# Last part of a cross attention in three steps of four chunks, two norm columns beside the tokens, and a split end

## The edit

1. The gain and offset of the first norm travel as two more columns of the tokens' transfer (`x_in`, 130 columns in place of 128) and leave `cols`. `cols` (now 27 columns) is loaded from SyncE's queue behind `mask_k`, and first waited for in the second norm.
2. The last part of the second cross attention goes in three steps of four chunks in place of four of three. The first two parts keep their four steps of three.
3. The last step's exponential is two instructions, three chunks and then one.
4. The copies of the last output are made one by ScalarE and one by VectorE, in place of both by ScalarE, and two filler matmuls in place of four stand ahead of the last `pick_pe`.

```diff
+LAST_CHUNKS = 4
+TOTAL_STEPS = 2 * STEPS + NC // LAST_CHUNKS
...
-        x, xb = sb("x", [128, D]), sb("xb", [128, D])
+        x_in, xb = sb("x_in", [128, D + 2]), sb("xb", [128, D])
+        x = x_in[:, 0:D]
...
-            sp.dma_start(x[:, :], a["x"]).then_inc(sem("x_in"), 16)
+            sp.dma_start(x_in[:, :], a["x"]).then_inc(sem("x_in"), 16)
             sp.dma_start(sa_wq[:, :], a["sa_wq"]).then_inc(sem("sa_wq_in"), 16)
             sp.dma_start(sa_wk[:, :], a["sa_wk"]).then_inc(sem("sa_wk_in"), 16)
             sp.dma_start(sa_wv[:, :], a["sa_wv"]).then_inc(sem("sa_wv_in"), 16)
             sp.dma_start(mask_k[:, :, :], a["mask_k"]).then_inc(sem("mask_k_in"), 16)
+            sp.dma_start(cols[:, :], a["cols"]).then_inc(sem("cols_in"), 16)
...
             act.dma_start(ident[:, :], a["ident"]).then_inc(sem("ident_in"), 16)
-            act.dma_start(cols[:, :], a["cols"]).then_inc(sem("cols_in"), 16)
...
-            if n == "ln0":
+            if n == "ln1":
                 dve.wait_ge(*upto("cols_in", 16))
...
+        def step(p):
+
+            u = min(p // STEPS, B)
+            chunks = STEP_CHUNKS if u < B else LAST_CHUNKS
+            return u, (p - u * STEPS) * chunks, chunks
+
         def exp_step_act(act, p):
 
-            u = p // STEPS
-            cols_ = STEP_CHUNKS * TILE_HEADS[u] * S
+            u, first, chunks = step(p)
+            cols_ = chunks * TILE_HEADS[u] * S
             act.wait_ge(*upto("ca1.s", p + 1))
             if p >= 2:
                 act.wait_ge(*upto("ca1.pv", p - 1))
-            act.activation(pT_step[p % 2][:, 0:ROW_TILES * cols_].rearrange("p (k r x) -> p r k x", k=STEP_CHUNKS, r=ROW_TILES),
-                           ps[0:KP, SCORE_BANK:SCORE_BANK + ROW_TILES, 0:cols_].rearrange("p r (k x) -> p r k x", k=STEP_CHUNKS),
-                           ACT.Exp, scale=scale1).then_inc(sem("ca1.p"), 1)
+            to = pT_step[p % 2][:, 0:ROW_TILES * cols_].rearrange("p (k r x) -> p r k x", k=chunks, r=ROW_TILES)
+            src = ps[0:KP, SCORE_BANK:SCORE_BANK + ROW_TILES, 0:cols_].rearrange("p r (k x) -> p r k x", k=chunks)
+            if p < TOTAL_STEPS - 1:
+                act.activation(to, src, ACT.Exp, scale=scale1).then_inc(sem("ca1.p"), 1)
+                return
+            act.activation(to[:, :, 0:chunks - 1], src[:, :, 0:chunks - 1], ACT.Exp, scale=scale1).then_inc(sem("ca1.p"), 1)
+            act.activation(to[:, :, chunks - 1], src[:, :, chunks - 1], ACT.Exp, scale=scale1).then_inc(sem("last_p"), 1)
...
             for c in chunks:
+                if u == B and c == NC - 1:
+                    pe.wait_ge(*upto("last_p", 1))
                 for t in range(4):
...
+            last_output(act, act.copy, 0, "ca1.o")
+
+        def last_output(eng, copy, b, signal):
+            eng.wait_ge(*upto("ca1.pv", TOTAL_STEPS))
+            eng.wait_ge(*upto("o_zero", 1))
+            copy(o_sb[half(b), 4:6, b, 0:S], ps[half(b), VALUE_SUMS[B], 0:QT].rearrange("p (h s) -> p h s", s=S)
+                 ).then_inc(sem(signal), 1)
...
-            pe.wait_ge(*upto("ca1.o", (2, 4)[e]))
+            pe.wait_ge(*upto("ca1.o", 2 + e))
+            if e == 1:
+                pe.wait_ge(*upto("last_o", 1))
...
-            for p in range(PARTS * STEPS):
-                u, s = p // STEPS, p % STEPS
+            for p in range(TOTAL_STEPS):
                 scores1_step_pe(pe, p)
...
                 if p == PICKS_AT:
                     pick_pe(pe, 0)
-            value_step_pe(pe, PARTS * STEPS - 1)
-            keep_clock_pe(pe, 3, 4)
+            value_step_pe(pe, TOTAL_STEPS - 1)
+            keep_clock_pe(pe, 3, 2)
             pick_pe(pe, 1)
...
             picked_dve(dve, 0)
+            last_output(dve, dve.tensor_copy, 1, "last_o")
             picked_dve(dve, 1)
...
-            ln_dve(dve, "ln0", v(0, "ln1_g"), v(0, "ln1_b"))
+            ln_dve(dve, "ln0", x_in[:, D:D + 1], x_in[:, D + 1:D + 2])
```

More of the change, by code:

```diff
@@ L89 @@
 TURN_BANKS = (5, 5, 2, 4)
-COLS = [("L0_xattn_ln1_g", 1), ("L0_xattn_ln1_b", 1), ("L0_xattn_ln2_g", 1), ("L0_xattn_ln2_b", 1),
+COLS = [("L0_xattn_ln2_g", 1), ("L0_xattn_ln2_b", 1),
         ("L0_xattn_ln3_g", 1), ("L0_xattn_ln3_b", 1), ("L0_xattn_ff_b1", 2 * FB),
@@ L672, in value_step_pe @@
         def value_step_pe(pe, n):
-            u, first = n // STEPS, n % STEPS * STEP_CHUNKS
-            chunks, bank = range(first, first + STEP_CHUNKS), VALUE_SUMS[u]
+            u, first, count = step(n)
+            chunks, bank = range(first, first + count), VALUE_SUMS[u]
             pe.wait_ge(*upto("ca1.p", n + 1))
@@ L708, in output1_act @@
         def output1_act(act, u):
-            act.wait_ge(*upto("ca1.pv", STEPS * (u + 1)))
             if u < B:
+                act.wait_ge(*upto("ca1.pv", STEPS * (u + 1)))
                 act.copy(o_sb[:, 0:4, u, 0:S], ps[:, VALUE_SUMS[u], 0:2 * QT].rearrange("p (h s) -> p h s", s=S)
@@ L1165, in scores1_step_pe @@
         def scores1_step_pe(pe, p):
-            u, c = p // STEPS, p % STEPS * STEP_CHUNKS
+            u, c, chunks = step(p)
             width = TILE_HEADS[u] * S
@@ L1177, in scores1_step_pe @@
                 pe.wait_ge(*upto("ca1.p", p))
-            for k in range(STEP_CHUNKS):
+            for k in range(chunks):
                 keys = slice((c + k) * KP, (c + k + 1) * KP)
@@ L1770, in laid_out @@
         own = {
-            "x": np.concatenate([w("x")[mine], w("x")[mine, 2 * S - SLOT:S]], axis=1).reshape(B * SLOT, D),
+            "x": np.concatenate([np.concatenate([w("x")[mine], w("x")[mine, 2 * S - SLOT:S]], axis=1).reshape(B * SLOT, D),
+                                 w("L0_xattn_ln1_g")[:, None], w("L0_xattn_ln1_b")[:, None]], axis=1),
             "ctx": np.pad(np.concatenate([w("ctx_768")[mine], extra], axis=2).reshape(B, KP, NC, CA),
```

## What the kernel has to compute

```python
# layer 0, first lines: S = 56 tokens, D_MODEL = 128, 16 heads of 64
h = _layernorm(x, ln1_g, ln1_b)          # normalised, * g + b
x = _attention(h, h, sa_wq, sa_wk, sa_wv, sa_wo, sa_bo) + x
...
# layer 1, cross attention: 16 heads of 8, 1500 context rows
h = _layernorm(x, ln2_w, ln2_b)
q = (h @ q_w + q_b).reshape(B, T, H, HD).transpose(0, 2, 1, 3)
k = (enc @ k_w + k_b).reshape(B, S, H, HD).transpose(0, 2, 1, 3)
v = (enc @ v_w + v_b).reshape(B, S, H, HD).transpose(0, 2, 1, 3)
attn = jnp.einsum('bhtd,bhsd->bhts', q, k) * scale
attn = jnp.where(enc_mask[:, None, None, :], neg, attn)
attn = jax.nn.softmax(attn, axis=-1)
ca = jnp.einsum('bhts,bhsd->bhtd', attn, v).transpose(0, 2, 1, 3).reshape(B, T, C)
x = x + ca @ out_w + out_b
```

## Baseline

| | us |
|---|---|
| Device time, median of 3 runs | 206.58 (206.38 to 206.78) |
| Device time of the profiled execution | 206.5 |
| Span of its slowest core (core 7) | 204.7 |
| Spans of the other cores | 202.1 to 203.9 |
| TensorE busy | 186.8 (91% of the span) |
| VectorE, ScalarE, GpSimd busy | 113.5, 113.7, 60.1 |
| Granted TensorE clock, mean of each core | 0.999 to 1.000 |

### Its profile

The page is one execution under the profiler, slowest core; times in us unless marked ns, Lnnn a source line. Parts: engine busy times, 40 slices in busy tenths (PEclk is TensorE's granted clock), DMA queues, the critical chain, the costliest instruction groups (busy, mean ns, idle before and its releaser), DMA issues.

```text
span 204.7 us, 4113 instructions; the slowest of 8 cores (202.1 to 204.7 us)
## 1 busy us (share of the span) xinstructions
PE 186.8 (91%) x1698; PEld 152.7 (75%) x1698; DVE 113.5 (55%) x216; ACT 113.7 (56%) x190; POOL 60.1 (29%) x78
## 2 busy tenths in 40 slices
PE   0498979989999999999999999999999999998894
PEld 0395968768888878888887799688676767776794
DVE  4128865978866747574223235734997894750031
ACT  2025655658778778578797466442313446555522
POOL 7701037896314422422256054121400000000010
PEclk9999999999999999999999999999999999999999
DMA  5999791000000000000000000000000000000000
GB/s 89 302 288 315 221 267 70 2 5 0 2 0 3 0 0 0 3 0 0 0 0 5 0 0 0 3 0 3 2 0 0 3 3 0 3 3 3 3 0 13
DMA packets 3458, 8.25 MB, mean 40 GB/s; under 512 B 784, under 2 KB 1296, under 8 KB 3440
## 3 DMA queue, kind: packets, MB, share of 16 engines
q1 hardware_dynamic: 3152, 7.91, 13.3%
q10 hardware_dynamic: 288, 0.08, 0.2%
HBM read 7.92 MB, written 0.07 MB: 39 GB/s over the span
## 4 chain that ended last, share of the span: by engine, by line
PE 78%; DVE 11%; ACT 4%; DMA 3%; issue 2%; POOL 1%; ACTq 0%; DVEq 0%; POOLq 0%
PE ps L1181 5%; PE ps L1052 5%; PE ps L615 5%; PE ps L608 5%; PE ps L662 5%; PE ps L664 4%; PE ps L609 4%; PE ps L663 4%; PE ps L527 3%; DMA cols<-in_cols 3%; PE ps L669 3%; PE ps L350 3%; PE ps L1252 3%; DVE pmax L547 3%; PE ps L294 3%; DVE pmax L1086 2%
## 5 line engine op out<-in xcount | busy, mean ns | idle before, releaser
L642 POOL TENSOR_TENSOR p_lo<-pT,p_hi 125x448 fp32r<-125x448 f32 x20 | 23.8, 1189 | 40.9 <-ACT p_hi L638 40.9
L623 ACT ACTIVATE pT<-ps 125x448 f32<-125x448 f32 x48 | 26.2, 545 | 13.5 <-PE ps L615 12.5
L632 ACT ACTIVATE pT<-ps 125x2016 f32<-125x2016 f32 (+1 forms) x12 | 20.0, 1665 | 19.4 <-PE ps L1181 19.4
L638 ACT CAST p_hi<-pT 125x448 fp32r<-125x448 f32 x48 | 27.3, 568 | 1.4
L554 DVE TENSOR_REDUCE pmax<-ps 128x1 f32<-128x500 f32 x30 | 19.9, 676 | 11.7 <-PE ps L527 11.7
L321 POOL TENSOR_TENSOR rstd<-var,neg_half 128x1 f32<-128x1 f32 x6 | 3.3, 556 | 75.2 <-DVE var L303 75.2
L642 DVE TENSOR_TENSOR p_lo<-pT,p_hi 125x448 fp32r<-125x448 f32 x28 | 18.4, 658 | 12.3 <-ACT p_hi L638 11.9
L1086 DVE TENSOR_REDUCE pmax<-ps 112x1 f32<-112x500 f32 x30 | 18.5, 672 | 5.4 <-PE ps L1052 5.3
L608 PE MATMUL ps<-q_lo,c_hi 96*125 96x448 f32 x48 | 18.2, 380 | 0.0
L662 PE MATMUL ps<-p_hi,cv_hi 125*97 125x448 f32 x48 | 17.7, 369 | 0.1
L615 PE MATMUL ps<-q_hi,c_hi 97*125 97x448 f32 x48 | 17.7, 369 | 0.0
(11 more groups left out here) (188 smaller groups left out, 363.1 us busy)
## 6 DMA issues: line engine op xcount, KB each, us to landing
ctxa<-in_ctx SPq DMA_DIRECT2D x2, 594.0 KB, 11.2
full<-in_full SPq DMA_DIRECT2D x1, 535.0 KB, 14.2
sa_wq<-in_sa_wq SPq DMA_DIRECT2D x1, 512.0 KB, 6.6
sa_wk<-in_sa_wk SPq DMA_DIRECT2D x1, 512.0 KB, 7.6
sa_wv<-in_sa_wv SPq DMA_DIRECT2D x1, 512.0 KB, 8.6
sa_wo<-in_sa_wo SPq DMA_DIRECT2D x1, 512.0 KB, 10.2
ca_wq<-in_ca_wq SPq DMA_DIRECT2D x1, 512.0 KB, 14.0
ca_wo<-in_ca_wo SPq DMA_DIRECT2D x1, 512.0 KB, 19.0
```

What stands on the lines that cost most here:

```text
L623: act.activation(pT[g % DEPTH], ps[0:KP, 2 + g % 3, 0:HS], ACT.Exp, scale=scale).then_inc(sem(n + ".p"), 1)
L638: act.copy(p_hi[g % DEPTH][:, :], pT[g % DEPTH][:, :]).then_inc(sem("ca0.ph"), 1)
L642: eng.tensor_tensor(p_lo[g % DEPTH][:, :], pT[g % DEPTH][:, :], p_hi[g % DEPTH][:, :].bitcast(F32), ALU.subtract).then_inc(sem("ca0" + sig ...
```

## Expected

The prediction took three waits on the chain as the bound: start 0.6, last part 0.1 and end 0.55 us sum to 1.25, so 206.58 becomes 205.3, taken as 205.4 us for slow early matmuls; range 204.7 to 206.2.

## On the chip

The kernel now needs 1.0% less time.

The changed kernel takes 204.51 us (median of 4 executions, 204.23 to 204.67) against 206.66 us before in the same comparison: ratio 0.9896, 95% interval 0.9879 to 0.9914, so 2.15 us or 1.0% faster. The forecast was 205.4 us in a range of 204.7 to 206.2.

A forecast was written before the change was run, and what follows sets the result against it.

The forecast's parts named there:

- the size of the last part: Last part of second cross attention: three four-chunk steps save about 0.6 us, the pick takes nearly all, 0.1 us left.
- The start: First norm to first query matmuls: without the wait for the columns these come about 0.6 us sooner, not more.
- the end: Behind the last values: two fillers beside two parallel copies give 0.5 to 0.6 us back, summed as 0.55.
- the cap: First query matmuls: they also need weights landing near 7.8 us, so at most about 0.6 us is gained.
- the weights' landing: Query weights at the start: issued at 1.16 us, 6.6 us under way, so landed near 7.8 us.
- took 0.1 us off: First matmuls: slow at first, an earlier start need not bring the faster rate earlier; 205.4 us taken instead of 205.3.
- the four terms: Last part's TensorE groups: four-chunk scores 1.22 us, a value step 1.04 (used twice), the pick 1.07.
- The feared side: Start gives nothing, slower TensorE after the shorter filler cancels the end's gain: 206.8 us; chance of slower 0.04.

## Afterwards

### Why the prediction was right in direction and too small

**The main cause.** The kernel became 2.15 us faster (206.66 to 204.51) by two independent gains: a start that no longer waits for a small transfer, and a shorter last part with a shorter end. With the start changed alone the kernel was 0.82 us faster (0.72 by the mean span of the eight cores), with the last part and the end changed alone 0.91 us (0.89 by the mean span). The forecast of 1.2 us had both. The step that failed most is the size of the last part: the forecast left 0.1 us of it, and 0.54 us was measured. The start gave 0.1 us more than its 0.6 (0.72), the end 0.2 us less than its 0.55 (0.37), which hid part of the first error. A further 0.3 us is the distance of the slowest core from the mean of the cores, and its cause is open.

**The start.** The forecast said: the norm's last step waits for the columns until 7.94 us, but the weights of the first matmuls land near 7.8, so at most 0.6 us is to be had. The wait and the cap were read rightly for the removed wait: before, the first query matmuls of the eight cores started 0.67 us after their weights had landed (7.78 against 7.11 on the mean), after the change 0.15 us (6.94 against 6.79), so 0.52 us came from this. With that wait removed and the columns still issued beside the weights, the mean span fell by 0.53 us. The step that failed is that the weights' landing was taken as fixed, and as the same on every core. On the slowest core it went from 7.76 to 6.74 us. Most of that is scatter between cores (5.1 to 6.6 us after issue before, 5.1 to 6.2 after), but where the small transfers stand counts too: moving the 14.5 KB of columns behind the first weights gave 0.19 us more by the mean span (standard error 0.09), and four such transfers put back beside them took 0.45 us away (standard error 0.12). The Trainium skill, in DMA: Bandwidth & Descriptors, section Queues, rings and completion order, says that each DMA engine takes turns between the queues that have work for it, a packet at a time; in Issuing engines are not separate DMA queues, that transfers of different issuers end up on the same 16 engines. The times of the runs agree with both (0.19 and 0.45 us); the weights' own landing was too scattered to show it. In the four profiles with the columns beside them the weights landed 5.95 us after issue on the mean of all cores, in the three with the columns behind them 5.73, and this difference of 0.22 us has a standard error of 0.18. That the cost goes through the weights' landing is plausible and not shown.

The forecast also took 0.1 us off, since an earlier start need not bring the faster rate of the first matmuls earlier. It did: from the first query matmul to the first values matmul the mean of the eight cores is 5.8 us before and after (5.5 to 6.1 in the profiles of the other kernels).

**The last part.** The forecast said: three steps of four save 0.6 us of alternation, but the pick falls into the last step and takes nearly all of it, 0.1 us is left. The mechanism was right: on core 2 of the changed kernel the last values start at 191.04 us, 0.99 us after the pick, while the exponential of the first three chunks had ended at 190.57 and that of the last chunk at 191.01; and with the exponential whole again, the values still followed the pick. The term was mis-sized: 0.54 us was left (10.26 to 9.71 or 9.72 us, on every core). The forecast added the busy times of the rows, while TensorE starts the next group before the last one's busy time is over. From start to start four chunks of scores took 1.07 us (forecast 1.22), a value step of four 0.91 (forecast 1.04, used twice), the pick 0.99 (forecast 1.07). These differences are 0.15 + 0.26 + 0.08 = 0.49 us, which is the missing 0.44 us but for small terms in the hand-overs and the rounding. The timeline before had most of it already (core 7; start us, us, instruction, idle before it):

```profile
188.24 0.92 PE L1181 MATMUL ps<-q_bd,k_t 32*125 32x112 f32 x24 [0.70 <-ACT pT L632]
...
189.09 0.78 PE L669 MATMUL ps<-pT,vals 125*32 125x112 f32 x24
...
190.80 0.92 PE L1181 MATMUL ps<-q_bd,k_t 32*125 32x112 f32 x24
```

The scores of three chunks take 0.85 us until the values start, the values 0.71 until the pick starts (189.80), the pick 1.00 until the next scores, against 0.92, 0.78 and 1.07 busy. With these distances and the same 4/3, the four terms are 1.13 + 0.95 + 1.00 + 0.95 = 4.03 us, against 4.37 in the forecast and 3.88 measured. So 0.34 us of the 0.49 comes from adding busy times and 0.15 from scaling by 4/3.

The finer exponential had been given no term of its own, rightly: with it whole again, the values ended at the same 9.71 or 9.72 us after the first scores.

**The end.** The forecast said 0.5 to 0.6 us from two fillers beside two parallel copies. It was 0.44 us from the last values to the last pick (1.00 to 0.56), and 0.07 us of it was given back behind the start of the pick, in the mean of eight cores (9.86 to 9.93 us to the end). That lies in the pick itself: VectorE starts on its result 0.55 us after the pick's first matmul before and 0.63 after, and from there to the end it is 9.3 us both times. The busy time of the fillers was again taken for their time: four of them hold TensorE for 1.00 us and not for 1.16. No run separates the fillers from the copies; before, the second of ScalarE's two copies ended at 194.50 us, 0.34 before the pick, so the shorter filler alone can have given no more than that.

**The sum.** 0.72 for the start and 0.89 for the rest make 1.61 us by the mean of the cores, and the whole change measured there 1.66 (203.47 to 201.81, 46 and 10 executions). The time is that of the slowest core, and there the two means are 1.98 us apart. The remaining 0.3 us is the distance of the slowest core from the mean, 1.14 us before and 0.81 after. Neither half alone narrowed it clearly (1.09 us each, with standard errors of 0.16 and 0.05), and in the whole change with four spare transfers it was 1.08 (0.15). Whether it is the change or chance stays open. A forecast built on one core's rows can't contain it. The last 0.2 us are scatter between comparisons: 2.15 us in the first one, 1.98 between the means of all executions.

**The feared side.** The slower ending named in the forecast (no gain at the start, matmuls slower behind a shorter filler: 206.8 us) didn't come: the granted clock was 1.000 on all cores, and the stretch from the last pick to the end grew by 0.07 us.

### What to carry to other kernels

Sum pipelined TensorE groups by the distance from one start to the next, not by their busy time; here busy times overstated the groups of scores, values and picks by 0.06 to 0.08 us each and four fillers by 0.16, and with the scaling by 4/3 they turned a gain of 0.54 us into 0.1. Look at the rows of all cores before a term is taken from the slowest: here every core took the same 168.8 us through the middle of the kernel, and the spread of the time came from the first 15 us, from the landing of the first weights and from the rate of the first matmuls. A small operand that the first step needs belongs in a transfer that this step waits for anyway (0.53 us here), and the other small transfers behind the first large one (0.19 us, standard error 0.09).

### What the runs showed of the hardware that was not expected

The first 32 matmuls behind the first norm, 16 for the queries and 16 for the keys, run at two rates while the granted clock reads 1.00 throughout, which is the 2.4 GHz level. On core 3 of the changed kernel the 16 of the keys take 1.95 us, on core 2 3.11 us (timeline, start us, us, instruction):

```profile
7.25 3.64 PE L353 MATMUL ps<-hT,sa_wq 128*128 128x128 f32 x16 [1.70 <-DMA sa_wq<-in_sa_wq]
10.73 1.95 PE L353 MATMUL ps<-hT,sa_wk 128*128 128x128 f32 x16
```

```profile
6.87 3.75 PE L353 MATMUL ps<-hT,sa_wq 128*128 128x128 f32 x16 [1.60 <-DMA sa_wq<-in_sa_wq]
10.42 3.11 PE L353 MATMUL ps<-hT,sa_wk 128*128 128x128 f32 x16
```

The stretches around them, of core 2 and then of core 3 (the stretch and its us; busy us of TensorE, its weight loads, VectorE, ScalarE, GpSimd; granted clock, DMA share, GB/s):

```profile
6.90:13.40 6.50, 6.50 (x32) 6.44 (x32) 0.92 (x2) 1.17 (x2) 2.10 (x3) 1.00 0.94 310
```

```profile
7.20:12.60 5.40, 5.34 (x32) 5.27 (x32) 0.67 (x2) 1.17 (x2) 1.82 (x2) 1.00 0.95 292
```

That is 0.22 us for each matmul at first (10.42 - 6.87 us for 16 on core 2) and 0.12 later (1.95 us for 16 on core 3), and the faster rate comes at different times on different cores, after a TensorE that had been nearly idle since the start. On core 3 the stretch of the slow matmuls (7.25 to 10.73 us) has a granted clock of 1.00 and a DMA share of 0.92, that of the fast ones (10.73 to 12.62) 1.00 and 1.05: the slow rate doesn't go with a heavier load of the DMA engines. Over the eight cores, the time from the first query matmul to the first values matmul is 5.3 to 6.6 us before and 5.2 to 6.6 after, with the same mean, 5.8 us: it adds to the scatter between cores and nothing to the difference between the kernels. The Trainium skill, in TensorE: Matmul & The Clock Gate, section What's actually happening, says that the array starts at half rate and that activity releases it. The rates of the two groups of rows agree with it (a ratio of 1.8); the granted clock of the same stretch doesn't show it, so the early rate has to be read from the matmuls themselves. No run here varied what TensorE does before them, so the cause of the two rates isn't shown.
